# A new table of places for the side stages of a pipelined vision block on one Trainium2 core

## Chip, core and metric

The program runs on one core of one Trainium2 chip. The metric is the device time of one execution in microseconds (us). Engines: TensorE (PE, with its weight loads PEld), VectorE (DVE), ScalarE (ACT), GpSimd (POOL) and SyncE (SP), which issues the DMAs. Each engine works through its own instructions in program order and waits at semaphores for the others.

## What is computed

128 images of 64 x 64 x 4 become 65 tokens of 64 channels each. A token embedding and a class token come first, then a selective scan (state size 48) with a spectral feed-forward part, then a mixture of eight experts, top 2. Cut to what matters:

```python
h = concat([cls_tok, tok(x)])                      # 65 tokens per image
xm, res = split(ln(ln(layernorm(h))) @ w_in)
xc = silu(conv(xm))
delta = softplus(dt @ w_dt + b_dt)
xs = cumsum(dB_u * dA_cumsum, axis=1) / (dA_cumsum + 1e-12)
y = einsum('bldn,bln->bld', xs, Cm) + u * D        # 48 states n
x = x + (y * silu(res)) @ w_out
f = relu(ln(x) @ fc1_w * bn1_s + bn1_b)            # then rfft, complex mix, irfft, fc2
h = h + moe(layernorm(h))                          # router, gelu experts, top 2
```

## The kernel before, in words

The images are worked through in 8 blocks of 16. All blocks pass through `iteration(i, ip, pre, post)`, which every engine has in its own version. Iteration 0 and iteration 7 stand alone; the six between them run in a hardware loop of two iterations a turn.

An iteration has 48 steps, one for each scan step n of block i. A step is: DVE multiplies du by Bt in PSUM (L1095) and scans (L1104) into `xs`; ACT makes the factor `a` (Exp, L840) and `m` (Tanh, L849); POOL forms `wz` = xs times Ct (L592), then `m` = m times wz (L599); PE folds both into the sum `psY` (`add_w` of step n-2 and `add_z` of step n-3 are issued in step n). In steps 7, 15, 23, 31, 39 and 47 (`BOTH`) DVE does POOL's share itself, from PSUM (L1109, L1114, L1117). Below, "scan 5" is the scan of step 5, "w(2)" and "z(2)" PE's two additions for step 2.

The buffers tie the engines together. `xs` and `wz` have two slots: scan n waits for POOL's wz(n-2), and wz(n) waits until PE has added w(n-2). `m` has three slots: ACT's m(n) waits for PE's z(n-3). In every third step PE runs `pull_du`, which waits for the scan before it and lays out du for the next three steps; DVE's multiply waits for that.

Around this run some 150 **side stages**, each an entry in the four table strings EARLY, PRE, LATE and OWN: PRE prepares block i+1 (tokens `turn`, norms `ln0`, `ln2`, gates `res`, convolutions `cv0`, `cv1`, softplus `v0`, `v1`, `bc`, the reversed sum `dsum`), EARLY and LATE finish block i-1 (the last token `tail_*`, `yg*`, `proj`, `x1`, `hx`, the norm `ln3`, the spectral quarters `f0`, `dft0`, `mix0`, `fc20` to `fc23`, `idft`, `ln4`, then `logits`, `route*`, `hid*`, `gelu*`, `comb*`, `pick*`, `gate*`, `acc*`, `fin*`, `out_turn`), OWN belongs to block i. A number after the name is its turn: turn 3n, 3n+1 or 3n+2, written below as place n:0, n:1 or n:2.

`side_work_at` calls a stage where its turn comes. What a place means differs by engine:

- PE: n:0 is ahead of z(n-3), n:1 between it and pull_du with w(n-2), n:2 after w(n-2).
- DVE: n:0 is between multiply n and scan n, n:1 after scan n, n:2 after the extra work of a BOTH step.
- ACT: n:0 is ahead of a(n), n:1 between a(n) and m(n), n:2 after m(n).
- POOL: n:0 and n:1 are between wz(n) and m times wz, n:2 after it.

At the same place the order is that of the table's list. A stage's PE, ACT and DVE parts have entries of their own (`dft1` on PE, `dft1_out` on ACT), and the second waits for the first. A stage that waits holds up everything behind it on its engine. The prologue (block 0) and the epilogue (block 7) run the stages in list order without places.

Of the kernel before, what the change touches and what calls it, by code (L numbers as in the profile page):

```python
# [64 lines left out]
LATE = """ln3_c:13 ln3_s:16 ln3_v:16 ln3_r:16 ln3_d:17 f0:17 f0_out:21 dft0:25 dft0_out:25 mix0:26 mix0_out:28 fc20:30
    fc20_out:31 f1:34 f1_out:34 dft1:34 dft1_out:36 mix1:38 mix1_out:40 fc21:49 fc21_out:49 f2:51 f2_out:50
    dft2:52 dft2_out:54 mix2:54 mix2_out:56 fc22:58 fc22_out:58 f3:59 f3_out:59 dft3:60 dft3_out:60 mix3:60
    mix3_out:61 fc23:62 fc23_out:62 idft:64 hA:65 ln4_c:67 ln4_s:68 ln4_v:69 ln4_r:70 ln4_d:70 logits:71  # L70
    logits_out:71 hid0:71 hid0_out:71 route0:72 hid1:76 hid1_out:74 route1:72 hid2:78 hid2_out:78 route2:72
    hid3:78 hid3_out:81 route3:72 gelu0:81 pair_exp:84 route4:83 route5:83 comb0:82 comb0_out:91 comb1:93
    comb1_out:97 pick0:99 gate0:97 pick1:99 gate1:103 pick2:109 gate2:106 pick3:109 gate3:108 acc0_a:112
    acc0_b:115 fin0:118 hid4:115 hid4_out:118 hid5:116 hid5_out:119 hid6:121 hid6_out:122 hid7:123
    hid7_out:122 gelu1:127 pick4:127 gate4:127 pick5:129 gate5:127 pick6:129 gate6:130 pick7:135 gate7:133
    acc1_a:138 acc1_b:139 fin1:139 out_turn:142 out_out:143""".split()
# [1521 lines left out]
```

## Time and profile before

| | us |
|---|---|
| median of 3 runs | 2165.4 (2162.65 to 2174.58) |
| time of the profiled execution | 2159.96 |
| its span | 2158.1 |
| PE, DVE, ACT, POOL busy | 1493.9, 1709.1, 1389.7, 1674.6 |
| mean granted TensorE clock | 0.731 |

No engine is busy all the time. DVE (79% of the span) and POOL (78%) are close to each other, and the rest of the span is waiting. The chain of work that ended last is spread over DVE (34%), PE (20%), issue (17%), ACT (11%) and POOL (8%).

### The profile page before, as it was taken

Reading aid. Unit: us, or ns where it says so; the run is one execution under the profiler, and the core shown is the slowest. Engines: PE = TensorE matmul, PEld = TensorE weight load, DVE = VectorE, ACT = ScalarE, POOL = GpSimd, SP = SyncE. Lnnn points to the kernel's source line nnn. Section 1 sums busy time; section 2 is a strip of 40 time slices with the busy share of each in tenths; the row PEclk is TensorE's granted clock in tenths of the full one; section 3 lists DMA queues with packets and bytes.
Section 4 is the critical chain, followed back from the end, with each engine's and each line's share of the span. In section 5 each row is a group of like instructions: output and inputs, shape, how many; then the busy total and the mean of one; then the engine's idle time right before and its main releaser. Section 6 shows DMA issues by size and latency. Waiting matters only on the chain.

```text
span 2158.1 us, 33007 instructions
## 1 busy us (share of the span) xinstructions
PE 1493.9 (69%) x11822; PEld 729.9 (34%) x11822; DVE 1709.1 (79%) x1363; ACT 1389.7 (64%) x1882; POOL 1674.6 (78%) x789
## 2 busy tenths in 40 slices
PE   5375668757678576776678666876767766776675
PEld 3132114422344223442244322542234422332263
DVE  2579987899778996799868897789977999789902
ACT  3475557776587664875677664876658756676623
POOL 0489997979877886888879697797978888888910
PEclk8585558876797567886688666986678866785765
DMA  1724532434324432254414343244332543233200
GB/s 70 190 66 126 129 100 55 113 90 100 92 73 117 116 79 71 75 132 110 104 41 122 92 102 86 60 110 117 90 85 68 138 103 93 60 80 75 50 1 5
DMA packets 66847, 193.34 MB, mean 90 GB/s; under 512 B 14448, under 2 KB 22640, under 8 KB 66416
## 3 DMA queue, kind: packets, MB, share of 16 engines
q1 hardware_dynamic: 66672, 191.09, 35.4%
q8 instruction: 99, 1.62, 0.3%
q14 instruction: 76, 0.62, 0.1%
HBM read 172.96 MB, written 13.84 MB: 87 GB/s over the span
## 4 chain that ended last, share of the span: by engine, by line
DVE 34%; PE 20%; issue 17%; ACT 11%; POOL 8%; DMA 1%; DVEq 1%; POOLq 0%; SPq 0%; ACTq 0%
PE ps L1130 20%; DVE xs L1104 15%; DVE ps L1095 8%; POOL wz L592 3%; DVE ps L1104 3%; POOL m L599 3%; ACT m L849 2%; ACT a L840 2%; DVE ps L1114 2%; DVE m L1117 2%; DMA Ct<-bc_scratch 1%; DVE room L973 1%; ACT L644 1%; DVE room L1066 1%; POOL tail L562 1%
## 5 line engine op out<-in xcount | busy, mean ns | idle before, releaser
L592 POOL TENSOR_TENSOR wz<-xs,Ct 128x1024 f32<-128x1024 f32 x336 | 746.7, 2222 | 209.7 <-DVE xs L1104 151.9
L1104 DVE TENSOR_TENSOR_SCAN xs<-a,ps 128x1024 f32<-128x1024 f32 x336 | 768.0, 2286 | 139.5 <-POOL wz L592 70.4
L599 POOL TENSOR_TENSOR m<-m,wz 128x1024 f32<-128x1024 f32 x336 | 792.7, 2359 | 52.5 <-ACT m L849 22.3
L849 ACT ACTIVATE m<-dsum_t,eps_col,Ahalf 128x1024 f32<-128x1024 f32 x384 | 474.3, 1235 | 378.3 <-PE ps L1130 371.1
L1095 DVE TENSOR_TENSOR ps<-ps,Bt 128x1024 f32<-128x1024 f32 x384 | 472.4, 1230 | 37.2 <-issue 10.0
L840 ACT ACTIVATE a<-delta_t,Aneg 128x1008 f32<-128x1008 f32 x384 | 431.4, 1123 | 10.0 <-DMA delta_t<-delta_scratch 9.8
L1130 PE MATMUL ps<-m,pack 128*32 128x256 f32 x3072 | 333.4, 521 | 99.3 <-POOL m L599 96.1
L1130 PE MATMUL ps<-du,pack 32*128 32x512 f32 x512 | 205.6, 890 | 168.9 <-DVE xs L1104 144.4
L1130 PE MATMUL ps<-wz,pack 128*32 128x256 f32 x2688 | 284.9, 504 | 50.1 <-POOL wz L592 49.7
L1130 PE MATMUL ps<-room,pack 64*128 64x260 f32 (+5 forms) x1134 | 221.8, 469 | 63.5 <-ACT room L784 20.9
L1130 PEld LDWEIGHTS ps<-m,pack 128*32 128x32 f32 x3072 | 93.8, 135 | 272.9 <-POOL m L599 159.7
L1130 PEld LDWEIGHTS ps<-room,pack 128*128 128x128 f32 (+4 forms) x1134 | 120.5, 194 | 168.2 <-issue 59.0
L1130 PEld LDWEIGHTS ps<-wz,pack 128*32 128x32 f32 x2688 | 77.4, 130 | 231.6 <-issue 125.5
L1130 PEld LDWEIGHTS ps<-du,pack 32*128 32x128 f32 x512 | 50.8, 242 | 234.5 <-DVE xs L1104 189.4
L1104 DVE TENSOR_TENSOR_SCAN ps<-a,ps 128x1024 f32<-128x1024 f32 x48 | 110.2, 2296 | 8.6 <-ACT a L840 4.2
L824 ACT ACTIVATE x_end<-xs 128x16 f32<-128x16 f32 x336 | 73.6, 219 | 53.5 <-DVE xs L1104 50.7
L1114 DVE SCALAR_TENSOR_TENSOR ps<-m,ps 128x1024 f32<-128x1024 f32 x48 | 59.0, 1229 | 33.0 <-ACT m L849 31.3
L1130 PE MATMUL ps<-room,pick 24*128 24x260 bf16 x128 | 36.6, 392 | 50.4 <-DVE room L973 48.5
L784 ACT ACTIVATE room<-ps,pack 128x520 f32<-128x520 f32 x64 | 43.6, 684 | 37.5 <-PE ps L1130 37.4
L1130 PE MATMUL ps<-ln,pack 128*128 128x260 f32 x128 | 38.0, 422 | 41.9 <-ACT ln L640 30.2
L1130 PE MATMUL ps<-tokd,room 128*128 128x128 f32 x256 | 61.8, 404 | 4.7 <-DVE H L891 4.7
L1130 PEld LDWEIGHTS ps<-tokd,room 128*128 128x128 f32 x256 | 60.3, 329 | 8.3 <-issue 8.3
(192 smaller groups left out, 1729.7 us busy)
## 6 DMA issues: line engine op xcount, KB each, us to landing
delta_t<-delta_scratch SPq DMA_DIRECT2D x128, 520.0 KB, 4.7
dsum_t<-dsum_scratch SPq DMA_DIRECT2D x128, 520.0 KB, 6.4
Bt<-bc_scratch SPq DMA_DIRECT2D x24, 520.0 KB, 7.9
Ct<-bc_scratch SPq DMA_DIRECT2D x24, 520.0 KB, 7.9
room<-x_dram SPq DMA_DIRECT2D x16, 512.0 KB, 7.2
delta_scratch<-room SPq DMA_DIRECT2D x8, 520.0 KB, 7.1
dsum_scratch<-room SPq DMA_DIRECT2D x8, 520.0 KB, 2.8
bc_scratch<-room SPq DMA_DIRECT2D x8, 390.0 KB, 3.1
```

The lines of the kernel that those rows point to most:

```text
L562: pool.tensor_tensor(a_last[:, :, :], a_last[:, :, :], x_end[:, p, :, :], ALU.mult)\
L592: pool.tensor_tensor(img(wz[:, p, :], GRID), img(xs[:, p, :], GRID), head(Ct[:, ip, n % NG, :]), ALU.mult).then_inc(s["w_done"], 1)
L599: pool.tensor_tensor(m[:, n % 3, :], m[:, n % 3, :], wz[:, p, :], ALU.mult)\
L784: act.activation(two(hid[:, r % 4, :]), pair(r + 1, final(b))[:, :, 0:Q], ACT.Identity, bias=w("b1")[:, r % 4:r % 4 + 1]).then_inc(s["hid_ ...
L824: act.activation(x_end[:, p, n, :], xs[:, n % 2, GRID - 1::GRID], ACT.Copy, scale=2.0)\
L840: act.activation(a[:, n % 2, :, 1:GRID], img(delta_t[:, g % 2, :])[:, :, 1:GRID], ACT.Exp, scale=Aneg[:, n:n + 1]).then_inc(s["a_ready"], 1)
L849: act.activation(img(m[:, n % 3, :], GRID), head(dsum_t[:, g % 2, :]), ACT.Tanh, scale=Ahalf[:, n:n + 1], bias=eps_col[:, 3:4]).then_inc(s ...
L1095: dve.tensor_tensor(img(flat(x_banks(n)), GRID), img(flat(du_banks(n)), GRID), head(Bt[:, ip, n % NG, :]), ALU.mult)\
L1104: dve.tensor_tensor_scan(to, a[:, p, :, :].rearrange("p e l -> p (e l)"), flat(x_banks(n)), 0.0, ALU.mult, ALU.add).then_inc(s["x_done"], 1)
L1114: dve.scalar_tensor_tensor(flat(x_banks(n)), m[:, n % 3, :], 1.0, flat(x_banks(n)), ALU.add, ALU.mult)\
L1117: dve.tensor_tensor(img(m[:, n % 3, :], GRID), img(flat(x_banks(n)), GRID), head(Ct[:, ip, n % NG, :]), ALU.mult).then_inc(s["once_done"], 1)
L1130: return pe.matmul(o, lhsT, rhs, start=start, stop=stop, skip_group_check=True)
```

## The change

Only the numbers in the four strings change; names, their order in the lists and all other code stay. The core of the diff:

```diff
-EARLY = """yg3:3 tail_ax:0 tail_x:0 tail_z:0 tail_y:9 yg_last:12 proj:13 x1:15 hx:8 hx_b:16""".split()
+EARLY = """yg3:1 tail_ax:0 tail_x:0 tail_z:0 tail_y:5 yg_last:7 proj:13 x1:15 hx:8 hx_b:16""".split()
-    cv0_t:39 cv0_u:39 cv1_a:42 cv1_b:42 cv1_t:43 cv1_u:41 v0:45 v0_abs:44 v1:46 v1_abs:46 v_exp:46 v0_rnd:43
-    v0_err:44 v0_log:44 v0_sum:44 v0_du:45 bc0:48 bc0_out:46 v1_rnd:46 v1_err:45 v1_log:45 v1_sum:45
-    v1_du:47 bc1:49 bc1_out:51 dsum:55 d_last:63""".split()
+    cv0_t:39 cv0_u:38 cv1_a:41 cv1_b:41 cv1_t:43 cv1_u:41 v0:46 v0_abs:46 v1:47 v1_abs:48 v_exp:48 v0_rnd:46
+    v0_err:47 v0_log:47 v0_sum:47 v0_du:47 bc0:50 bc0_out:49 v1_rnd:46 v1_err:47 v1_log:48 v1_sum:50
+    v1_du:52 bc1:52 bc1_out:51 dsum:60 d_last:58""".split()
-LATE = """ln3_c:13 ln3_s:16 ln3_v:16 ln3_r:16 ln3_d:17 f0:17 f0_out:21 dft0:25 dft0_out:25 mix0:26 mix0_out:28 fc20:30
-    fc20_out:31 f1:34 f1_out:34 dft1:34 dft1_out:36 mix1:38 mix1_out:40 fc21:49 fc21_out:49 f2:51 f2_out:50
+LATE = """ln3_c:13 ln3_s:16 ln3_v:16 ln3_r:17 ln3_d:18 f0:22 f0_out:24 dft0:26 dft0_out:27 mix0:30 mix0_out:32 fc20:33
+    fc20_out:32 f1:34 f1_out:36 dft1:37 dft1_out:37 mix1:38 mix1_out:39 fc21:39 fc21_out:40 f2:42 f2_out:43
-OWN = """yg0:40 yg1:75 tail_U:78 tail_A:81 tail_dBu:105 tail_a:131 yg2:114""".split()
+OWN = """yg0:40 yg1:76 tail_U:79 tail_A:82 tail_dBu:82 tail_a:141 yg2:114""".split()
```

Of the part not shown, these moves are spoken of below: `ln0_x` 19 to 21, `ln0_d` 23 to 24, `ln2_d` 25 to 27, `res1` 34 to 32, `pair_exp` 84 to 85, `gate5` 127 to 129, `acc1_b` 139 to 140, `out_turn` 142 to 140; `fin1` 139 to 140.

**PE in steps 1 to 3 of an iteration.** The rows with `u_last` and `tail` are `tail_y`, that with `du` is `pull_du`, `wz` is w(0), `m` a z. Before:

```order
L1130 MATMUL ps<-m,pack 32x256 x4
L1500 ISA
L1130 MATMUL ps<-du,pack 128x512 x2
L1510 REGISTER_ALU
L1130 MATMUL ps<-u,diagD 32x256 x4
L1476 REGISTER_ALU
L1130 MATMUL ps<-wz,pack 32x256 x4
L1412 REGISTER_ALU
L1130 MATMUL ps<-u_last,diagD 32x4 x16
L1130 MATMUL ps<-tail,pack 32x12 x64
```

and now:

```order
L1130 MATMUL ps<-m,pack 32x256 x4
L1412 REGISTER_ALU
L1130 MATMUL ps<-u_last,diagD 32x4 x16
L1130 MATMUL ps<-tail,pack 32x12 x64
L1500 ISA
L1130 MATMUL ps<-du,pack 128x512 x2
L1510 REGISTER_ALU
L1130 MATMUL ps<-u,diagD 32x256 x4
L1476 REGISTER_ALU
L1130 MATMUL ps<-wz,pack 32x256 x4
```

`tail_y` has moved ahead of `pull_du`, of the u times diagD matmuls and of w(0).

**PE in steps 13 and 14.** The row with `w_conv` is the second convolution (`cv1_a`, `cv1_b`), `fc2s` is `fc21`, `bias` and `fc1s` are `f2`, the `m` row after them is z(11). Before:

```order
L1130 MATMUL ps<-m,pack 32x256 x4
L1476 REGISTER_ALU
L1130 MATMUL ps<-wz,pack 32x256 x4
L1130 MATMUL ps<-room,w_conv 128x260 x8
L1130 MATMUL ps<-m,pack 32x256 x4
L1500 REGISTER_ALU
L1130 MATMUL ps<-du,pack 128x512 x2
```

and now:

```order
L1130 MATMUL ps<-fc2s,room 66x64 x4
L1130 MATMUL ps<-m,pack 32x256 x4
L1476 REGISTER_ALU
L1130 MATMUL ps<-wz,pack 32x256 x4
L1130 MATMUL ps<-room,w_conv 128x260 x8
L1130 MATMUL ps<-bias,ones 65x512
L1130 MATMUL ps<-fc1s,room 65x128 x4
L1130 MATMUL ps<-m,pack 32x256 x4
L1500 REGISTER_ALU
L1130 MATMUL ps<-du,pack 128x512 x2
```

`fc21` and `f2` have come in ahead of z(10) and z(11).

**DVE in steps 14 and 15.** L962 are the roundings `v0_rnd` and `v1_rnd`, which wait for ACT's Exp in `v_exp`. Before:

```order
L1104 SCALAR_TENSOR_TENSOR xs<-a,ps 128x1024
L962 TENSOR_SCALAR room<-room 128x520
L1095 TENSOR_TENSOR ps<-ps,Bt 128x1024
L1104 SCALAR_TENSOR_TENSOR ps<-a,ps 128x1024
L962 TENSOR_SCALAR room<-room 128x520
L1109 TENSOR_SCALAR x_end<-ps 128x16
```

and now:

```order
L1095 TENSOR_TENSOR ps<-ps,Bt 128x1024
L1104 SCALAR_TENSOR_TENSOR ps<-a,ps 128x1024
L962 TENSOR_SCALAR room<-room 128x520 x2
L1109 TENSOR_SCALAR x_end<-ps 128x16
```

Both roundings now stand behind scan 15.

## Rows read from the trace of the kernel before

**Rows 1.** Page, part 5: line, engine, op, count, busy and mean ns, idle before.

```profile
L592 POOL TENSOR_TENSOR wz<-xs,Ct 128x1024 f32<-128x1024 f32 x336 | 746.7, 2222 | 209.7 <-DVE xs L1104 151.9
L1104 DVE TENSOR_TENSOR_SCAN xs<-a,ps 128x1024 f32<-128x1024 f32 x336 | 768.0, 2286 | 139.5 <-POOL wz L592 70.4
L599 POOL TENSOR_TENSOR m<-m,wz 128x1024 f32<-128x1024 f32 x336 | 792.7, 2359 | 52.5 <-ACT m L849 22.3
```

**Rows 2.** Busy time by stretch: length, engines with counts, granted clock, DMA share, GB/s.

```profile
1333.00:1342.00 9.00, 5.36 (x188) 3.22 (x184) 4.72 (x6) 3.63 (x4) 8.84 (x5) 0.50 0.02 4
...
1398.00:1412.00 14.00, 9.61 (x81) 4.63 (x81) 8.55 (x7) 12.92 (x19) 13.32 (x7) 1.00 0.34 77
...
1322.00:1572.00 250.00, 180.88 (x1464) 89.14 (x1468) 212.01 (x166) 172.00 (x234) 209.94 (x97) 0.75 0.36 90
```

**Rows 3.** Timeline of PE, steps 2 to 4: start, duration, form, idle before.

```profile
1328.21 2.08 PE L1130 MATMUL ps<-du,pack 32*128 32x512 f32 x4 [10.06 <-DVE xs L1104]
1330.22 1.08 PE L1130 MATMUL ps<-u,diagD 128*32 128x256 f32 x8
...
1333.23 1.24 PE L1130 MATMUL ps<-tail,pack 128*32 128x12 f32 x78
1336.45 0.87 PE L1130 MATMUL ps<-tail,pack 128*32 128x12 f32 x49 [1.97 <-issue]
...
1341.86 3.74 PE L1130 MATMUL ps<-gate,w_out_half 32*64 32x260 f32 x32 [1.19 <-DVE gate L1026]
```

**Rows 4.** Timeline of POOL in the same steps.

```profile
1330.46 2.20 POOL L573 TENSOR_TENSOR tail<-tail,Ct 128x768 f32<-128x768 f32 x1
...
1339.50 2.17 POOL L592 TENSOR_TENSOR wz<-xs,Ct 128x1024 f32<-128x1024 f32 x1
...
1347.58 1.29 POOL L579 TENSOR_TENSOR hx<-H,x 128x520 f32<-128x520 f32 x1 [3.48 <-ACT x L799]
```

**Rows 5.** Timeline of PE, steps 6 to 14.

```profile
1356.05 7.73 PE L1130 MATMUL ps<-tokd,room 128*128 128x128 f32 x32
...
1397.83 2.02 PE L1130 MATMUL ps<-room,w_conv 64*128 64x260 f32 x16
1399.79 0.64 PE L1130 MATMUL ps<-m,pack 128*32 128x256 f32 x8
```

**Rows 6.** Timeline of ACT, steps 12 to 15.

```profile
1394.22 1.24 ACT L849 ACTIVATE m<-dsum_t,eps_col,Ahalf 128x1024 f32<-128x1024 f32 x1 [3.35 <-PE ps L1130]
...
1409.12 1.07 ACT L765 ACTIVATE room<-room 128x1040 f32<-128x1040 f32 x1
```

**Rows 7.** Timeline of DVE, steps 13 to 35.

```profile
1400.57 0.42 DVE L997 TENSOR_TENSOR gate<-ps,gate 128x256 f32<-128x256 f32 x1 [0.33 <-PE ps L1130]
...
1403.96 2.29 DVE L1104 TENSOR_TENSOR_SCAN xs<-a,ps 128x1024 f32<-128x1024 f32 x1
1410.23 0.99 DVE L962 TENSOR_SCALAR room<-room 128x520 f32<-128x520 f32 x1 [3.98 <-ACT room L765]
...
1429.24 4.27 DVE L988 TENSOR_TENSOR_SCAN room<-room,not_last 128x1040 f32<-128x1040 f32 x1
...
1455.00 1.23 DVE L1114 SCALAR_TENSOR_TENSOR ps<-m,ps 128x1024 f32<-128x1024 f32 x1 [1.10 <-ACT m L849]
...
1477.08 2.11 DVE L1066 TENSOR_SCALAR room<-room 65x16 f32<-65x16 f32 x1
...
1512.81 1.57 DVE L1018 TENSOR_TENSOR tail<-ps,Bt 128x768 f32<-128x768 f32 x1
```

**Rows 8.** Timeline of POOL, steps 15 to 18.

```profile
1411.30 1.29 POOL L400 TENSOR_TENSOR room<-room 128x520 f32<-128x520 f32 x1 [0.37 <-DVE room L962]
...
1431.28 4.21 POOL L592 TENSOR_TENSOR wz<-xs,Ct 128x1024 f32<-128x1024 f32 x1
```

**Rows 9.** All instructions that read not_last: durations min/median/max, first and last start.

```profile
L988 DVE TENSOR_TENSOR_SCAN room<-room,not_last x8: 2310/4240/4267, 66.3 to 1680.6; 128x1040 f32<-128x1040 f32 x8
```

**Rows 10.** Timeline of DVE, step 42.

```profile
1548.20 0.70 DVE L973 TENSOR_TENSOR room<-ps,room 128x520 f32<-128x520 f32 x1 [0.70 <-PE ps L1130]
```

More of the change, by code:

```diff
@@ L56 @@
 QSTEPS = DST // 4
-EARLY = """yg3:3 tail_ax:0 tail_x:0 tail_z:0 tail_y:9 yg_last:12 proj:13 x1:15 hx:8 hx_b:16""".split()
-PRE = """pads:0 turn:19 h_out:22 ln0_c:23 ln0_s:23 ln0_v:23 ln0_r:24 ln0_d:23 ln0_x:19 ln2_c:26 ln2_s:25 ln2_v:26
-    ln2_r:25 ln2_d:25 ln2_a:25 res0:28 res0_t:29 res0_g:30 res1:34 res1_t:34 res1_g:33 cv0_a:36 cv0_b:37
-    cv0_t:39 cv0_u:39 cv1_a:42 cv1_b:42 cv1_t:43 cv1_u:41 v0:45 v0_abs:44 v1:46 v1_abs:46 v_exp:46 v0_rnd:43
-    v0_err:44 v0_log:44 v0_sum:44 v0_du:45 bc0:48 bc0_out:46 v1_rnd:46 v1_err:45 v1_log:45 v1_sum:45
-    v1_du:47 bc1:49 bc1_out:51 dsum:55 d_last:63""".split()
@@ L67 @@
-LATE = """ln3_c:13 ln3_s:16 ln3_v:16 ln3_r:16 ln3_d:17 f0:17 f0_out:21 dft0:25 dft0_out:25 mix0:26 mix0_out:28 fc20:30
-    fc20_out:31 f1:34 f1_out:34 dft1:34 dft1_out:36 mix1:38 mix1_out:40 fc21:49 fc21_out:49 f2:51 f2_out:50
[L69 to L76, printed above, removed]
@@ L77 @@
-OWN = """yg0:40 yg1:75 tail_U:78 tail_A:81 tail_dBu:105 tail_a:131 yg2:114""".split()
+EARLY = """yg3:1 tail_ax:0 tail_x:0 tail_z:0 tail_y:5 yg_last:7 proj:13 x1:15 hx:8 hx_b:16""".split()
+PRE = """pads:2 turn:19 h_out:22 ln0_c:22 ln0_s:23 ln0_v:22 ln0_r:23 ln0_d:24 ln0_x:21 ln2_c:26 ln2_s:25 ln2_v:26
+    ln2_r:25 ln2_d:27 ln2_a:27 res0:28 res0_t:28 res0_g:28 res1:32 res1_t:33 res1_g:33 cv0_a:37 cv0_b:37
+    cv0_t:39 cv0_u:38 cv1_a:41 cv1_b:41 cv1_t:43 cv1_u:41 v0:46 v0_abs:46 v1:47 v1_abs:48 v_exp:48 v0_rnd:46
+    v0_err:47 v0_log:47 v0_sum:47 v0_du:47 bc0:50 bc0_out:49 v1_rnd:46 v1_err:47 v1_log:48 v1_sum:50
+    v1_du:52 bc1:52 bc1_out:51 dsum:60 d_last:58""".split()
@@ new lines @@
+LATE = """ln3_c:13 ln3_s:16 ln3_v:16 ln3_r:17 ln3_d:18 f0:22 f0_out:24 dft0:26 dft0_out:27 mix0:30 mix0_out:32 fc20:33
+    fc20_out:32 f1:34 f1_out:36 dft1:37 dft1_out:37 mix1:38 mix1_out:39 fc21:39 fc21_out:40 f2:42 f2_out:43
+    dft2:46 dft2_out:46 mix2:51 mix2_out:52 fc22:54 fc22_out:55 f3:57 f3_out:57 dft3:57 dft3_out:57 mix3:57
+    mix3_out:58 fc23:59 fc23_out:60 idft:59 hA:62 ln4_c:66 ln4_s:67 ln4_v:67 ln4_r:68 ln4_d:69 logits:71
+    logits_out:71 hid0:73 hid0_out:74 route0:72 hid1:75 hid1_out:75 route1:72 hid2:75 hid2_out:77 route2:72
+    hid3:77 hid3_out:79 route3:72 gelu0:79 pair_exp:85 route4:83 route5:83 comb0:82 comb0_out:89 comb1:94
+    comb1_out:96 pick0:94 gate0:99 pick1:101 gate1:101 pick2:102 gate2:102 pick3:103 gate3:105 acc0_a:109
+    acc0_b:112 fin0:114 hid4:112 hid4_out:117 hid5:117 hid5_out:120 hid6:119 hid6_out:120 hid7:121
+    hid7_out:121 gelu1:127 pick4:125 gate4:128 pick5:127 gate5:129 pick6:130 gate6:130 pick7:133 gate7:134
+    acc1_a:136 acc1_b:140 fin1:140 out_turn:140 out_out:143""".split()
```

## The prediction, made before the changed kernel was run

> **What bounds the kernel now.** I read the page's part 5 first, then the busy time by stretch, then the timelines of one iteration of the six alike. POOL needs 2.2 + 2.4 us for a step that it takes part in and DVE 3.7 (a 2.3 us scan and its multiply) [rows 1], but in every eighth step DVE does POOL's share and needs 6.4 (its two extra operations are as long as the multiply, 1.2 us each). So eight steps cost each of them about 32.3 us, and an iteration without side work about 194 us. It takes 250.0, with DVE busy 212.0 and POOL 209.9 [rows 2]. The difference is side work that one of the two must do itself, and some 38 us in which DVE waits, because a chain of side stages or PE's queue is late. Only these waits can be won or lost: the counts of all instructions stay. So I follow one iteration (1322 to 1572 us) stage by stage in the new order, with the durations of the rows, and note how far each scan stands from where it stands now. Durations under 2 us that have no row of their own (a norm's copy, `dft1`, `tail_a`) are read from the same timeline.
>
> **Steps 1 to 5: +1.9.** POOL's last tail product ends at 1332.7 [rows 4], and `tail_y` waits for it, now on PE ahead of `pull_du`, of the u matmuls and of w(0). PE stands still until 1332.7, then `tail_y` takes until 1337.3 (two rows with 2.0 us of missing issue between them), and only then come the three that are done before it today: 2.0 + 0.9 + 0.9 us (a group of eight 256-column matmuls lasts 1.1 and the next begins 0.9 later) [rows 3]. w(0) ends at 1341.1, so wz(2) moves from 1339.5 to 1341.2 [rows 4]. z(0), w(1) and z(1) follow at 0.9 each, and `proj` begins at 1343.7, not at 1341.9 [rows 3]. It frees `x1`, then `hx`, for which POOL already waits 3.5 us [rows 4], then wz(3) and scan 5: all 1.9 later. Ends: 0, if PE's clock is up by then (0.6 us a group as in [rows 5]), and 3.8, if all three count in full. I take 1.9, since the granted clock there is 0.50 [rows 2].
>
> **Steps 5 to 7: -1.9.** `f0` (1.5 us, and a wait for DVE's `ln3_d`) stood ahead of the 7.7 us of `turn` on PE [rows 5] and now comes after. `turn` can start when z(3) is through, which POOL allows at 1355.4 (hx + wz + m from 1349.5) [rows 1, 4]. That is the old start, so `h_out` and everything up to the BOTH step 7 is back on the old time.
>
> **Steps 8 and 9: +1.5.** `f0` and its copy now stand between `ln0` and `ln2`: PE reaches `ln2_c` 1.1 us later (f0 in, dft0 out), and ACT copies `dft0_out` (0.4) ahead of a(9). Moving `ln0_x` behind m times wz(6) gives POOL 2.3 us that it doesn't need there. Ends 0 and 1.5.
>
> **Steps 10 to 14: +3.1.** (a) ACT takes `fc20_out` at 10:2, but PE does `fc20` after `res1`: +0.7 at scan 11. (b) At 12:1 ACT stands between a(12) and m(12) until PE has done 16 convolution matmuls (2.0) [rows 5] and `dft1` (1.1). Today m(12) already waits 3.4 us for z(9) behind the first half of that convolution [rows 6], and `cv0_t`, `mix1_out` and a(13) wait behind it: +1.1. (c) `yg0` needs z(11), which today follows the second convolution at once [rows 5, 7]. Now `fc21` (with its wait for `mix1_out`) and `f2` (1.5) stand in the same queue: +1.3. Scan 14 comes 4.6 us later than now. Ends: 0, if ACT and PE pass each other without waiting, and 5.
>
> **Steps 14 to 16: -1.3.** Today the Exp of `v_exp` ends 6.2 us after scan 14's start, and DVE stands 4.0 us before the first rounding with scan 15 behind it [rows 6, 7]. `v_exp` moves one step on, behind `v1` at 15:2; its Exp ends 8.1 us after scan 14, that is 6.5 us later than now. But scan 15 goes ahead, and DVE waits only 2.3. Scan 16: +3.3.
>
> **Steps 16 to 23: +1.4.** POOL's eight softplus operations (11 us in either order) start with that Exp, 6.5 us later than now [rows 8]. From there POOL has no gap until step 22. DVE reaches scan 19 level with today, as `dsum` no longer stands at step 18. Then it comes at step 20: 4.3 us, where it takes 2.3 alone [rows 7, 9], and the wz beside it takes 4.2, where its like takes 2.2 [rows 1, 8]: one of them stands while the other runs. I keep 4.3 and a stretched wz, and scans 20 to 23 then wait for POOL: +4.7 at scan 23. The Trainium skill (SBUF — State Buffer, Who interferes with whom) says that a VectorE instruction with two SBUF inputs and a GpSimd one that reads SBUF exclude each other for the whole instruction, whichever begins first. By that rule the price depends on who begins first at step 20, the rows agree with the exclusion, and the sum would be the same, as scan 20 waits for that wz in both orders.
>
> **Steps 23 to 28: -1.4 and +0.6.** In step 23 m(23) and `ln4` are in time for L1114, which waits 1.1 us now [rows 7], and `hid0` leaves. In step 27 `tail_dBu` (1.6) comes in from step 35, and `yg1` costs 0.3 more behind the scan. Against that the first routing operation takes 2.1 us now, although it writes 16 columns [rows 7], since it meets POOL's m times wz; in the new order POOL has run dry by then: about -1.9, with the other shifts -0.5 to +0.9. Ends 0 and 2.5.
>
> **Steps 32 to 44: -2.0.** `tail_dBu` leaves step 35 (1.3 net), and `gate5` comes behind a multiply, so its 0.7 us of waiting goes [rows 7, 10]. **Steps 46 to 0: +0.5:** `acc1_b`, `fin1` and `tail_a` (0.8 us) now stand in a row ahead of a(47). The DMAs of `bc`, `delta` and `dsum` leave SP some 5 to 9 us later, but the loads that they gate are asked for again only from step 21 on, so I cost that at 0; on SP they hold back only each other.
>
> **Sum.** 1.9 - 1.9 + 1.5 + 3.1 - 1.3 + 1.4 - 1.4 + 0.6 - 2.0 + 0.5 = +2.4 us in each of six iterations, 14.4. Iteration 0 has no spectral stages but the later `v_exp` (+1), iteration 7 no `turn` to absorb the 1.9 (+2). Prologue and epilogue keep their order. Together +17: the profiled execution's 2160.0 becomes 2177, and from the median of 2165.4 it is 2182.
>
> **Rivals.**
> *Faster.* The waits of steps 8 to 14 are hidden and only the gains stay: scan 14 is then level, the Exp 1.9 late, scan 16 at -1.4, scan 23 at 0, the end of the iteration at -2.3. With an iteration 0 and 7 that gain as little, -16: 2150. For it: the moves in steps 14, 27, 35 and 43 take away waits that the timeline shows. Against it: three waits of ACT for PE within four steps, each behind matmuls with a known duration.
> *Level.* Half of both: `tail_y` costs nothing, because its 2.0 us of missing issue go while PE waits [rows 3], and the rest nets to the half us that is left: 2168.
> *Much slower.* PE now waits longer in steps 1, 10 to 13 and 16. If its clock falls there, a group of eight matmuls takes 1.1 us, as in [rows 3], not 0.6, as in [rows 5]. On about 11 us of side matmuls in steps 9 to 14 that is +9, about half of it on the path: +6.9 an iteration, 2165 + 44 = 2209. It decides from the point at which PE's waits in steps 10 to 13 bring the clock from the level of 2.4 GHz to that of 1.2. The Trainium skill (TensorE: Matmul & The Clock Gate, HAM oscillation — how this bites in real kernels) says that idle gaps between bursts bring the clock back down; by it this rival is the forecast, at 2209. I give it little, since steps 13 and 14 run at a granted clock of 1.00 although PE is idle there for 4.4 of 14.0 us [rows 2].
>
> **Numbers.** A measurement of this kernel can tell about 0.5%, 11 us, from no change. Forecast (2172 to 2195) 0.37, much slower 0.13, level 0.22, faster 0.28. So slower by over 0.5% 0.50, within 0.5% 0.22, faster 0.28. Predicted 2182; the range 2146 to 2208 leaves out some 0.14 below and 0.06 above.
>
> **What would show it.** Right: PE idle until `tail_y` and `pull_du` after it, with scan 3 some 3.5 us later from scan 0; `turn` no later than now from scan 0; ACT idle at 12:1 before `dft1_out`; DVE idle before `yg0` of 2 us or more; POOL without a gap from the softplus to step 22; `dsum` again over 4 us; L1066 short. Wrong: scan 14 within 1 us of its old distance from scan 0 (then it is the faster rival), or PE groups of 1.1 us in steps 10 to 14 (then the much slower one). The sum fails as a whole if an iteration differs by more than 3 us from 252.4, as then a wait that I did not follow ends last.

## The result, and the profile after

| | before | after |
|---|---|---|
| median | 2172.5 (2162.7 to 2174.6, 8 runs) | 2151.5 (2142.3 to 2162.2, 8 runs) |
| time of the profiled execution | 2160.0 | 2156.7 |
| its span | 2158.1 | 2154.9 |
| the same kernel profiled once more: time | 2172.9 | 2164.7 |
| mean granted clock, first and second profile | 0.731, 0.716 | 0.709, 0.703 |

The ratio is 0.991, 95% interval 0.988 to 0.994: the change makes the kernel 21 us faster, where 17 us slower was predicted. The four profiled executions don't show the 21 us by themselves: the first of before is 12 us under its median (2171.7 in a later set of 21 runs), and both of after are 5 and 13 us over 2151.5. On average they show before and after 6 us apart. So the profiles serve below for stretches, and the runs for sums.

The groups of part 5 that answer to [rows 1], of after: DVE's idle time ahead of the scan is shorter (139.5 to 114.1) and POOL's ahead of wz longer (209.7 to 238.9).

```profile
L592 POOL TENSOR_TENSOR wz<-xs,Ct 128x1024 f32<-128x1024 f32 x336 | 742.3, 2209 | 238.9 <-DVE xs L1104 164.3
L1104 DVE TENSOR_TENSOR_SCAN xs<-a,ps 128x1024 f32<-128x1024 f32 x336 | 767.8, 2285 | 114.1 <-ACT a L840 64.1
L599 POOL TENSOR_TENSOR m<-m,wz 128x1024 f32<-128x1024 f32 x336 | 796.4, 2370 | 53.3 <-ACT m L849 23.8
```

The distances between scans, means of the six iterations alike, in us:

| from scan to scan | before (two profiles) | after (two profiles) | predicted | difference of the means |
|---|---|---|---|---|
| 0 to 5 | 29.3, 29.3 | 28.5, 28.7 | +1.9 | -0.7 |
| 5 to 7 | 9.5, 9.5 | 8.2, 8.2 | -1.9 | -1.2 |
| 7 to 9 | 20.2, 20.2 | 21.2, 21.2 | +1.5 | +1.0 |
| 9 to 14 | 23.3, 23.0 | 27.2, 28.4 | +3.1 | +4.6 |
| 14 to 16 | 15.9, 15.7 | 12.2, 12.2 | -1.3 | -3.6 |
| 16 to 23 | 31.2, 33.3 | 34.2, 34.5 | +1.4 | +2.1 |
| 23 to 24 | 12.7, 13.4 | 10.8, 10.8 | -1.4 | -2.3 |
| 24 to 32 | 37.7, 37.7 | 38.2, 38.3 | +0.6 | +0.5 |
| 32 to 45 | 56.7, 56.9 | 55.6, 55.3 | -2.0 | -1.4 |
| 45 to the next 0 | 15.9, 15.8 | 16.1, 16.1 | +0.5 | +0.2 |

The differences add up to -0.8 us an iteration, where +2.4 was predicted. Iteration 0 is 1.5 us shorter (228.1 to 226.6, forecast +1), and iteration 7 takes 0.1 less from its scan 0 to its last (forecast +2).

**Steps 1 to 4.** PE's timeline of after, as [rows 3]. The start of the iteration is scan 0 at 1319.4.

```profile
1330.13 0.70 PE L1130 MATMUL ps<-u_last,diagD 128*32 128x4 f32 x30 [14.08 <-POOL tail L573]
...
1333.76 0.61 PE L1130 MATMUL ps<-tail,pack 128*32 128x12 f32 x29 [1.57 <-issue]
1334.30 2.08 PE L1130 MATMUL ps<-du,pack 32*128 32x512 f32 x4
1336.31 1.08 PE L1130 MATMUL ps<-u,diagD 128*32 128x256 f32 x8
...
1339.72 1.08 PE L1130 MATMUL ps<-m,pack 128*32 128x256 f32 x8
1340.73 2.03 PE L1130 MATMUL ps<-gate,w_out_half 32*64 32x260 f32 x32
```

`tail_y` stands ahead of `pull_du` as foreseen, and `proj` begins 21.3 us after scan 0, 1.5 later than before (19.8). But it takes 2.0 us, not 3.7 (in before one iteration of six had 2.0, in after all six): PE has had no gap for 7 us when it begins. What the order costs, the matmuls give back.

**Steps 11 to 14.** Busy time by stretch, from scan 11 to scan 14 of the six iterations; the third number from the end is the granted clock.

```profile
372.90:390.80 17.90, 16.14 (x145) 9.27 (x143) 12.08 (x10) 13.53 (x22) 16.79 (x8) 0.90 0.23 60
621.60:643.00 21.40, 19.64 (x150) 10.99 (x148) 12.16 (x10) 13.72 (x22) 16.97 (x8) 0.78 0.21 51
878.50:894.90 16.40, 14.64 (x145) 8.64 (x145) 12.13 (x11) 13.96 (x22) 16.09 (x8) 1.00 0.27 67
...
1385.70:1401.10 15.40, 13.64 (x141) 8.40 (x141) 12.17 (x10) 13.13 (x22) 15.08 (x8) 1.00 0.29 69
```

The same table of places gives 15.4 us at a clock of 1.00 and 21.4 at 0.78; before has 13.4 to 16.5 us here. ACT and DVE in a slow iteration of after:

```profile
1640.22 0.39 ACT L730 ACTIVATE room<-ps 128x264 f32<-128x264 f32 x1 [5.80 <-PE ps L1130]
1640.51 1.23 ACT L849 ACTIVATE m<-dsum_t,eps_col,Ahalf 128x1024 f32<-128x1024 f32 x1
...
1643.06 0.70 DVE L956 SCALAR_TENSOR_TENSOR u<-ps,room 128x520 f32<-128x520 f32 x1 [4.74 <-ACT ps L694]
...
1650.97 0.42 DVE L997 TENSOR_TENSOR gate<-ps,gate 128x256 f32<-128x256 f32 x1 [3.68 <-PE ps L1130]
```

The first row and the last are the two waits of the prediction, ACT at 12:1 for `dft1` and DVE ahead of `yg0`; between them `cv0_u` (L956) waits for ACT's `cv0_t`, which stands behind `dft1_out`. In a full-clock iteration the two are 2.20 and 1.96 us, at half clock 5.8 and 3.7: here the "much slower" rival exists, in three or four iterations of six. The clock was not set by any run, so that the waits grow because of it is read from neighbouring iterations of one program.

**Steps 14 to 16.** DVE of after, as [rows 7]:

```profile
1656.97 2.30 DVE L1104 TENSOR_TENSOR_SCAN ps<-a,ps 128x1024 f32<-128x1024 f32 x1
1660.70 0.77 DVE L962 TENSOR_SCALAR room<-room 128x520 f32<-128x520 f32 x2 [1.44 <-ACT room L765]
1661.39 0.17 DVE L1109 TENSOR_SCALAR x_end<-ps 128x16 f32<-128x16 f32 x1
```

The stand of 4.0 us ahead of the first rounding is 1.4, and the two roundings take 0.77 us together where they took 0.99 and 1.01, since POOL is idle when the first begins.

**Steps 18 to 20.** DVE, PE and ACT of after. `bias` and `fc1s` are `f3`, the first `pack,tail` (65x66) is `dft3`, the second (66x65) with `hx` is `idft`, L988 is `dsum`.

```profile
1673.48 1.97 PE L1130 MATMUL ps<-fc1s,room 64*65 64x128 f32 x8
1676.13 1.97 PE L1130 MATMUL ps<-pack,tail 65*128 65x66 f32 x8 [0.68 <-ACT tail L726]
...
1679.70 2.29 DVE L1104 TENSOR_TENSOR_SCAN xs<-a,ps 128x1024 f32<-128x1024 f32 x1 [3.31 <-ACT a L840]
...
1683.16 4.23 DVE L988 TENSOR_TENSOR_SCAN room<-room,not_last 128x1040 f32<-128x1040 f32 x1
1683.64 1.99 PE L1130 MATMUL ps<-pack,tail 66*128 66x65 f32 x16 [0.55 <-ACT tail L743]
1685.47 1.87 PE L1130 MATMUL ps<-hx,pack 128*128 128x260 f32 x4
1687.31 2.25 DVE L1104 TENSOR_TENSOR_SCAN xs<-a,ps 128x1024 f32<-128x1024 f32 x1
```

`dsum` takes its 4.2 us again. But `idft` now runs on PE while DVE is in it, and DVE goes from it to scan 20 without a wait. The wait of 3.3 us ahead of scan 19 is for ACT, which stands ahead of a(19) until PE has done `dft3`.

**Steps 20 to 24 of before,** second profile, the same view by stretch, and DVE and PE there. In the first profile four of the six had a clock of 0.80 to 0.86 and took 24.1 to 24.6 us.

```profile
423.30:450.30 27.00, 24.37 (x172) 14.33 (x164) 20.75 (x26) 19.64 (x32) 17.53 (x8) 0.68 0.50 119
...
1444.50:1473.50 29.00, 26.47 (x174) 14.47 (x172) 20.74 (x26) 19.59 (x32) 17.58 (x8) 0.65 0.46 109
```

```profile
1448.36 3.68 PE L1130 MATMUL ps<-pack,tail 66*128 66x65 f32 x16
1450.72 2.29 DVE L1104 TENSOR_TENSOR_SCAN xs<-a,ps 128x1024 f32<-128x1024 f32 x1 [2.54 <-ACT a L840]
1451.84 2.04 PE L1130 MATMUL ps<-hx,pack 128*128 128x260 f32 x4
...
1455.69 2.29 DVE L1104 TENSOR_TENSOR_SCAN xs<-a,ps 128x1024 f32<-128x1024 f32 x1 [1.42 <-ACT a L840]
```

And of after:

```profile
677.10:700.00 22.90, 20.14 (x139) 9.62 (x140) 20.70 (x26) 17.83 (x23) 17.93 (x8) 0.65 0.63 164
...
1435.20:1458.20 23.00, 18.55 (x159) 8.23 (x160) 20.70 (x27) 20.08 (x25) 17.92 (x8) 0.82 0.65 163
```

In before `idft` stands open here: at half clock it takes 5.5 us on PE and DVE waits 2.5 and 1.4, and the stretch is 24 to 29 us by the clock. In after it is gone from here, and the stretch is 23.0 us at 0.65 and at 0.82 alike, in five iterations of six. In the sixth (26.1 us in the first profile, 25.4 in the second) DVE still waits 3.3 or 2.7 us for PE behind `idft`: there the 4.2 us of `dsum` are too short to hide it.

### The profile page after: what moved, and what is told of

It reads as the page before. It is cut to its first block, busy times and chain, and to the rows that moved or that the text cites. A ratio compares the mean times of both kernels' runs of the same rounds, so it can differ in the third digit from the quotient of the medians.

```text
span 2154.9 us, 33007 instructions
## 1 busy us (share of the span) xinstructions
PE 1492.3 (69%) x11822; PEld 736.9 (34%) x11822; DVE 1691.8 (79%) x1363; ACT 1387.1 (64%) x1882; POOL 1674.1 (78%) x789
## 4 chain that ended last, share of the span: by engine, by line
PE 30%; DVE 24%; issue 14%; POOL 14%; ACT 13%; DMA 3%; DVEq 0%; SPq 0%; POOLq 0%; ACTq 0%
PE ps L1130 30%; DVE xs L1104 9%; DVE ps L1095 6%; POOL wz L592 5%; POOL m L599 4%; ACT m L849 3%; DVE ps L1104 2%; ACT a L840 2%; DVE ps L1114 2%; DVE m L1117 2%; DMA Ct<-bc_scratch 1%; ACT L644 1%; POOL tail L573 1%; DVE room L973 1%; ACT ln L646 1%
## 5 line engine op out<-in xcount | busy, mean ns | idle before, releaser
L592 POOL TENSOR_TENSOR wz<-xs,Ct 128x1024 f32<-128x1024 f32 x336 | 742.3, 2209 | 238.9 <-DVE xs L1104 164.3
L1104 DVE TENSOR_TENSOR_SCAN xs<-a,ps 128x1024 f32<-128x1024 f32 x336 | 767.8, 2285 | 114.1 <-ACT a L840 64.1
L1095 DVE TENSOR_TENSOR ps<-ps,Bt 128x1024 f32<-128x1024 f32 x384 | 472.8, 1231 | 51.4 <-PE ps L1130 21.2
L1130 PEld LDWEIGHTS ps<-m,pack 128*32 128x32 f32 x3072 | 101.7, 138 | 257.3 <-POOL m L599 146.4
L1130 PEld LDWEIGHTS ps<-room,pack 128*128 128x128 f32 (+4 forms) x1134 | 115.7, 193 | 185.8 <-issue 60.4
L1104 DVE TENSOR_TENSOR_SCAN ps<-a,ps 128x1024 f32<-128x1024 f32 x48 | 110.2, 2296 | 12.8 <-ACT a L840 9.2
L1114 DVE SCALAR_TENSOR_TENSOR ps<-m,ps 128x1024 f32<-128x1024 f32 x48 | 59.0, 1229 | 28.9 <-ACT m L849 27.2
L1130 PE MATMUL ps<-pack,tail 65*128 65x66 f32 (+1 forms) x360 | 55.7, 310 | 9.1 <-ACT tail L726 4.8
```

What stands on the lines that cost most here:

```text
L592: pool.tensor_tensor(img(wz[:, p, :], GRID), img(xs[:, p, :], GRID), head(Ct[:, ip, n % NG, :]), ALU.mult).then_inc(s["w_done"], 1)
L1095: dve.tensor_tensor(img(flat(x_banks(n)), GRID), img(flat(du_banks(n)), GRID), head(Bt[:, ip, n % NG, :]), ALU.mult)\
L1104: dve.tensor_tensor_scan(to, a[:, p, :, :].rearrange("p e l -> p (e l)"), flat(x_banks(n)), 0.0, ALU.mult, ALU.add).then_inc(s["x_done"], 1)
L1114: dve.scalar_tensor_tensor(flat(x_banks(n)), m[:, n % 3, :], 1.0, flat(x_banks(n)), ALU.add, ALU.mult)\
L1130: return pe.matmul(o, lhsT, rhs, start=start, stop=stop, skip_group_check=True)
```

## The experiments

The medians, and the ratios to before on the same chip with their 95% intervals. Differences of microseconds between runs are taken from the ratios below, times 2171 (so after stands at -20). The diffs of this section are cut to the entries that are spoken of; within a line, too, others are left out.

| run | what it is | us | ratio |
|---|---|---|---|
| e1 | before, tail_y early | 2168.7 | 1.000 (0.998 to 1.002) |
| e2 | after, tail_y late | 2150.3 | 0.991 (0.988 to 0.994) |
| e4 | before, steps 24 to 47 new | 2162.7 | 0.996 (0.994 to 0.998) |
| e6 | after, steps 24 to 47 old | 2163.4 | 0.996 (0.994 to 0.998) |
| e5 | after, softplus and spectral (14 to 23) old | 2163.7 | 0.997 (0.996 to 0.999) |
| e7 | before, softplus new | 2173.6 | 1.002 (0.999 to 1.004) |
| e15 | before, softplus new but dsum old | 2172.1 | 1.002 (1.000 to 1.003) |
| e12 | after, softplus old (spectral alone new) | 2191.6 | 1.008 (1.006 to 1.011) |
| e14 | after, dsum old | 2158.3 | 0.994 (0.992 to 0.996) |
| a2 | after again | 2150.1 | 0.990 (0.987 to 0.994) |
| e8 | after, dft1_out later | 2147.3 | 0.990 (0.986 to 0.993) |
| e10 | after, dft1_out, fc21, f2 later | 2149.8 | 0.990 (0.987 to 0.993) |
| e13 | after, dft1 first, f2 last | 2148.7 | 0.990 (0.987 to 0.994) |
| e11 | after, steps 5 to 14 old, fc21 and f2 later | 2135.5 | 0.984 (0.982 to 0.987) |

**The last token's product: e1 and e2.**

```diff
-yg3:3 tail_y:9 yg_last:12 pads:0
+yg3:1 tail_y:5 yg_last:7 pads:2
```

> The table of before, with only the four entries of the last token's product taken from after: yg3 3 to 1, tail_y 9 to 5, yg_last 12 to 7, pads 0 to 2. Theory (clock): with tail_y ahead, PE issues tail_y, du, u times diagD, w(0), z(0), w(1), z(1) in one row, its granted clock rises before proj begins, and proj takes 2.0 us where before takes 3.7; proj begins 1.5 later than in before (21.3 us after scan 0, before 19.8), ends level, and scan 5 comes 0.4 to 1 us earlier (28.8 after scan 0, before 29.2 or more). Whole kernel: about -6 us, 2166. Rival (order, as the prediction had it): proj stays at 3.7 us, scan 5 comes 1.9 later in each iteration: +13, 2185. Second rival: the earlier clock needs the rest of the new table; then this run shows proj at 3.7 us.

e2 is the same edit the other way, on after.

> The table of after, with only those four entries put back as in before (yg3:3 tail_y:9 yg_last:12 pads:0). Theory (clock): proj returns to 3.7 us at a granted clock of 0.5, scan 5 comes 29.2 us after scan 0 or later, and the kernel loses what it gained there: +6, 2158. Rival (order): without the product in the way scan 5 comes 1.9 earlier than in the prediction's sum and 0 to 1 earlier than in after: 2140 to 2151.

All matmuls of `proj`, minimum, median and maximum in ns, first in e1, then in e2:

```profile
L1130 PE MATMUL ps<-gate,w_out_half x256: 377/378/691, 327.8 to 2074.0; 32*64 32x260 f32 x128
```

```profile
L1130 PE MATMUL ps<-gate,w_out_half x256: 378/636/691, 327.3 to 2060.3; 32*64 32x260 f32 x128
```

The four entries alone switch `proj` between the two levels, in either table, so the clock theory holds for `proj`. It does not hold for the time: e1 is level with before and e2 with after. In the profile of e1 scan 5 comes 0.3 us earlier than in before, and steps 11 to 14 take 16.4 us, not 15: two of the six iterations have a clock of 0.74 and 0.75 there and take 19.3 and 19.2 us. The order theory's +1.9 is refuted too.

**The late half: e4 and e6.**

```diff
-hid0:71 hid1:76
+hid0:73 hid1:75
...
-yg1:75 tail_U:78 tail_A:81 tail_dBu:105 tail_a:131
+yg1:76 tail_U:79 tail_A:82 tail_dBu:82 tail_a:141
```

> The table of before, with only the entries of steps 24 to 47 taken from after (hid0 and all behind it in LATE, yg1, tail_U, tail_A, tail_dBu, tail_a). By the two profiles steps 24 to 28 take 0.4 us more and steps 32 to 45 1.1 less, so about -0.5 an iteration, -4 in all: 2168. Rival: the 21 us come mostly from here (the waits of the experts' stages that show in timed runs and not in the one profiled run of before): 2155 or less.

> The table of after, with the entries of steps 24 to 47 put back as in before. Theory: the late half is worth 1.3 us an iteration in steps 32 to 45 here too, as it was 7.6 us in the table of before: 2158 to 2161. Rival: steps 24 to 47 depend on where the half clock falls, and its worth here is 0 or has the other sign: 2146 to 2153.

Worth 9 us in the table of before and 12 in that of after; the theories had 4 and some 8. e4's profile has 20.1 us in place of 21.5 from scan 32 to 37 and 12.8 in place of 13.8 from 42 to 45, as after does against before, and e6's has the old 21.5 and 13.8.

**Softplus and spectral stages of steps 14 to 23: e5, e7, e12, e15, e14.** e5 puts both groups back:

```diff
-v0:46 v1:47 v_exp:48 v0_rnd:46
+v0:45 v1:46 v_exp:46 v0_rnd:43
...
-dsum:60 d_last:58 dft2:46
+dsum:55 d_last:63 dft2:52
...
-fc23:59 idft:59 hA:62
+fc23:62 idft:64 hA:65
```

> The table of after, with the softplus, bc, dsum and d_last stages and the spectral stages from dft2 to ln4 put back as in before (steps 14 to 23). Theory (port): the two roundings L962 meet POOL again and take 1.0 us each or more, and the stand of 4 us before them is back, so steps 14 to 24, which after does in 2.6 us less than before, return: +16, 2167. Rival (as the prediction had it): these steps are worth 1.3 us an iteration: +8, 2159. Second rival: the later softplus costs more in steps 16 to 23 than it gives in 14 to 16: faster than after.

14 us slower than after: in the table of after, most of the gain hangs on these two groups. Steps 14 to 16 take 15.9 us again. e7 moves only the first group, in the table of before:

```diff
-v0:45 v1:46 v_exp:46 v0_rnd:43
+v0:46 v1:47 v_exp:48 v0_rnd:46
...
-dsum:55 d_last:63
+dsum:60 d_last:58
```

> The table of before, with only the softplus, bc, dsum and d_last entries taken from after. Theory (softplus): the stand of 4.0 us before the first rounding and the roundings beside POOL go, steps 14 to 16 take 12.2 us instead of 15.7, steps 19 to 24 take no more than in after (30.6): about -13 us, 2157. Rival (clock): the gain lies in the spectral stages dft2 to ln4, which only in their new places keep steps 20 to 24 at 23.0 us whatever the granted clock is; then steps 20 to 24 still take 24 to 29 us here, dsum in step 20 adds its 3.9, and this run is level or slower: 2168 to 2176.

Steps 14 to 16 shrink from 15.7 to 11.6 us, and nothing is left of it: step 19 takes 9.7 us instead of 3.7, and steps 20 to 24 still 26.2 to 31.5. The run is level with before (0.999 to 1.004), and the softplus theory fell. e12 is the other corner, on after:

```diff
-v0:46 v1:47 v_exp:48 v0_rnd:46
+v0:45 v1:46 v_exp:46 v0_rnd:43
...
-dsum:60 d_last:58
+dsum:55 d_last:63
```

> The table of after, with only the softplus, bc, dsum and d_last entries put back as in before: the spectral stages dft2 to ln4 in their new places, dsum in step 18. With the run that puts both back (2164) and the run of softplus alone in the table before (level with it) it completes the square. Theory (overlap): the gain is that PE's dft3 and the product for hx lie under DVE's 4.2 us dsum in steps 19 and 20; either move alone gains little, and this run is at 2158 to 2166. Rival (spectral alone): the earlier spectral stages empty steps 20 to 24 of PE work by themselves: steps 20 to 24 at 23 us, and 2150 or less. Second rival (softplus alone): this run is level with the one that has both back, 2164, as all of the gain hangs on the softplus.

24 us slower than e5, and 18 slower than before: far out of every range given. DVE at scan 20 and in step 21. The multiply of step 21 waits for `pull_du`, which stands on PE behind `idft` and the product for `hx`, and scan 21 for ACT, which stood ahead of m(20) behind the same block:

```profile
1716.61 2.29 DVE L1104 TENSOR_TENSOR_SCAN xs<-a,ps 128x1024 f32<-128x1024 f32 x1 [0.28 <-ACT a L840]
1721.75 1.23 DVE L1095 TENSOR_TENSOR ps<-ps,Bt 128x1024 f32<-128x1024 f32 x1 [2.85 <-PE ps L1130]
1725.04 2.29 DVE L1104 TENSOR_TENSOR_SCAN xs<-a,ps 128x1024 f32<-128x1024 f32 x1 [2.06 <-ACT a L840]
```

PE's block is about as long as in after (1.99 and 1.96 us, 1.99 and 1.87 in after), and ACT waits for it as long (3.86 us ahead of m(20), 3.77 in after). The difference there is that DVE has no `dsum` to do meanwhile. e14 takes only that cover away, on after, and e15 gives the softplus move without it, on before:

```diff
-dsum:60
+dsum:55
```

> The table of after, with one entry changed: dsum 60 to 55, back in step 18 ahead of PE's dft3 and of the product for hx. Theory (overlap): steps 16 to 19 take 1 to 3 us more, step 19 falls from 7.6 to 4 to 6 us, and steps 20 to 24 grow by what dft3 and its successors now add openly; the sum of steps 16 to 24 is 1 to 3 us longer: +6 to +18, 2157 to 2169. Rival (place of dsum is indifferent): its 4.2 us and the 2 us that it adds to POOL's wz cost the same in step 18: 2151, steps 16 to 24 level.

> The table of before, with the softplus, bc and d_last entries of after, and dsum left at 55 (step 18). Theory (overlap): the stand before the roundings goes (steps 14 to 16 take 11.6 us instead of 15.7, 4.1 less), and what the softplus alone lost with dsum in step 20 (step 19 at 9.7 instead of 3.7) does not come: 2 to 4 us an iteration, -12 to -24 against before: 2148 to 2160. Rival: POOL, which starts its eight softplus operations later, gives the 4.1 us back in steps 16 to 20 whatever dsum does: level with before, 2166 to 2174.

e14 loses 8 us with one number: steps 16 to 19 and step 19 together are 1.6 to 2.0 us shorter than in after, but steps 20 to 24 take 27.7 us instead of 23.5 and 23.4 (means), with this wait of DVE for the work behind `idft`:

```profile
1437.36 1.23 DVE L1095 TENSOR_TENSOR ps<-ps,Bt 128x1024 f32<-128x1024 f32 x1 [4.43 <-PE ps L1130]
```

e15 is level with before, so the overlap theory's forecast of 12 to 24 us fell for this run. ACT and PE in step 19, and DVE's scan 20, show where the gain of steps 14 to 16 goes:

```profile
1431.64 0.96 ACT L776 ACTIVATE delta_last<-room,pack 128x16 f32<-128x16 f32 x4 [3.47 <-POOL room L413]
...
1433.76 0.64 PE L1130 MATMUL ps<-bias,ones 96*65 96x512 bf16 x1 [4.01 <-ACT tail L743]
...
1440.55 2.29 DVE L1104 TENSOR_TENSOR_SCAN xs<-a,ps 128x1024 f32<-128x1024 f32 x1 [5.32 <-ACT a L840]
```

In before `f3` and `dft3` run under `dsum` in step 18, at the full clock (1.1 us each). In e15 they come too late for it, through a meeting of two places that e7 shares and neither before nor after has. `d_last` (L776) has its new place 58, `fc22_out` (L743) its old one, 58 as well, and `d_last` is ahead of it in the list. ACT stands before `d_last` until POOL's last softplus operation is done, `fc22_out` waits behind it, and PE waits 4.0 us for `fc22_out` ahead of `f3` (the row with `bias`). From scan 16, `f3` begins after 17.2 us in e15 and 15.2 in e7, after 10 to 10.5 in before. In e15 `f3` and `dft3` so fall behind `dsum` and take 2.0 us each, ACT waits for them ahead of a(20), and DVE for ACT. In e7 `dsum` stands in step 20 and covers them but for 2.3 us, and `idft` comes open behind it. In after `fc22_out` is at 55, ahead of `d_last`. What softplus alone is worth in the table of before with `d_last` left at 63, no run shows.

So two chains of side stages, `f3` to `mix3` and `fc23` to `idft`, want cover, and there is one `dsum`. In after it covers the second, and the first costs 3.3 us ahead of scan 19.

The means of the six iterations, in us, put the moves side by side:

| run | softplus | spectral | dsum in step | 14 to 16 | 16 to 24 |
|---|---|---|---|---|---|
| before, two profiles | old | old | 18 | 15.9, 15.7 | 43.9, 46.7 |
| e7 | new | old | 20 | 11.6 | 50.6 |
| e15 | new | old | 18 | 11.6 | 50.3 |
| e5 | old | old | 18 | 15.9 | 44.8 |
| e12 | old | new | 18 | 15.9 | 47.3 |
| e14 | new | new | 18 | 12.2 | 47.7 |
| after, two profiles | new | new | 20 | 12.2, 12.2 | 45.0, 45.3 |

The softplus move takes 3.7 to 4.3 us out of steps 14 to 16 wherever it is made. With the spectral stages in their new places steps 16 to 24 don't take it back: e14 and e12 differ by it alone and lie 30 us apart, of which steps 14 to 16 are 22. The spectral move by itself costs 2.5 us in steps 16 to 24 (e12 against e5, 15 of the 24 us), and `dsum` in step 20 gives 2.4 to 2.7 of it back (after against e14).

**Steps 5 to 14: e8, e10, e13, e11.** e8 changes `dft1_out`, e10 also `fc21` and `f2`, e13 the order on PE:

```diff
-dft1:37 dft1_out:37 fc21:39 fc21_out:40 f2:42 f2_out:43
+dft1:37 dft1_out:38 fc21:39 fc21_out:40 f2:42 f2_out:43
+dft1:37 dft1_out:38 fc21:42 fc21_out:42 f2:45 f2_out:45
+dft1:36 dft1_out:37 fc21:40 fc21_out:41 f2:44 f2_out:44
```

> The table of after, with one entry changed: dft1_out 37 to 38, so that ACT copies it behind m(12) and not ahead of it. In after ACT waits ahead of that copy for PE, 2.2 us at the full clock and 5.8 at half, and steps 11 to 14 take 15.3 to 21.5 us. Theory (wait): steps 11 to 14 shrink by 1.1 us in iterations at the full clock and by up to 4 at half: -6 to -15 us against after, 2137 to 2146. Rival (queue): mix1 and fc21 on PE then wait for the later copy, z(10) and the second convolution stand behind them, and scan 14 is where it was: 2151. Clock rival: the phases of the half clock move elsewhere and the change can't be told from its own working: anything within 6 us of 2151.

> The table of after, with dft1_out at 38, fc21 and fc21_out at 42, f2 and f2_out at 45: both waits of steps 11 to 14 that the prediction named (ACT for dft1, z(11) behind f2) are gone. Theory (order): steps 11 to 14 take 13.4 to 16.5 us as in before, 3 less on average than in after, steps 14 to 16 rise by at most 1.4 as f2 now stands there: -10 to -18 us, 2133 to 2142. Rival: f2 in step 15 holds up z(12) and v0, and what is gained in steps 11 to 14 is lost in 14 to 16: 2151.

> The table of after, with dft1 at 36 (ahead of z(9) and the first convolution on PE, so that ACT's copy at 12:1 finds it done), fc21 at 40 (behind z(10)), fc21_out at 41, f2 and f2_out at 44 (behind w(12)). Theory (wait): ACT's 2.2 us ahead of the copy and DVE's 2.0 ahead of yg0 go, and m(12) waits for z(9) alone as in before: steps 11 to 14 take 13.4 to 15 us at the full clock, 3 us less an iteration on average: 2133 to 2142. Rival (clock): PE's stretches at half clock fall elsewhere, another segment grows by as much, and it stays within 4 us of 2151, as the two other shifts of these stages did (2147 and 2150).

In their profiles steps 11 to 14 take 16.1, 16.0 and 16.6 us on average (19.0 and 20.2 in after), but the medians are only 1 to 4 us better, inside the intervals, where the theories of all three had more (2133 to 2146). Half-clock iterations remain (18.3 to 19.3 us), and steps 20 to 24 lose some. I count them as undecided. e11 puts the whole group back, but for `fc21` and `f2`: they go to 42 and 45, not to their old 49 and 51, so that they stay ahead of `dft2`:

```diff
-ln0_x:21 res1:32
+ln0_x:19 res1:34
...
-f0:22 dft0:26 mix0:30 fc20:33
+f0:17 dft0:25 mix0:26 fc20:30
...
-dft1:37 fc21:39 f2:42
+dft1:34 fc21:42 f2:45
```

> The table of after, with the entries of steps 5 to 14 put back as in before (ln0, ln2, res, cv0, cv1, ln3, f0, dft0, mix0, fc20, f1, dft1, mix1), and fc21 and fc21_out at 42, f2 and f2_out at 45 so that they still come ahead of dft2. Theory (wait): steps 5 to 9 stay at 29.6 us, steps 11 to 14 return from 15.3 to 21.5 us to 13.4 to 16.5: 3 us an iteration, 2130 to 2140. Rival (clock): f2 in step 15 and the half clock elsewhere take it back: within 4 us of 2151.

14 us faster than after and 34 faster than before, the best version of the study. From scan 11 to scan 14, a fast iteration and the slowest:

```profile
870.40:885.80 15.40, 14.81 (x142) 8.02 (x142) 12.09 (x11) 11.86 (x21) 15.09 (x8) 1.00 0.30 71
...
1615.10:1631.50 16.40, 16.40 (x142) 8.77 (x142) 12.37 (x11) 12.05 (x21) 16.09 (x8) 0.90 0.27 67
```

No iteration falls to a clock of 0.78, and steps 14 to 16 keep their gain (11.9 us).

**Each kernel once more: before and after.**

> The kernel before once more, unchanged, for a second profile. Its profiled execution had taken 2160.0 us at a mean granted clock of 0.731, its timed runs have a median of 2170 at 0.713 to 0.727. Theory (clock): in this profile more of the six iterations have the granted clock low (0.62 to 0.68) in steps 20 to 24 and take 27 to 29 us there instead of 24.1, and its time is nearer to 2170. Rival: the segments are as in the first profile and the time differs by something spread evenly.

> The kernel after once more, unchanged, for a second profile and a narrower interval. Theory (clock): its steps 20 to 24 again take 22.9 to 23.1 us in most iterations whether the granted clock there is 0.65 or 0.82, steps 11 to 14 again 15.3 to 21.5 us with the clock, and the median is within 4 us of 2151. Rival: the first profile was a lucky one, as that of before was, and steps 20 to 24 take 26 us in most iterations.

The clock theory holds for before: all six iterations have the low clock in steps 20 to 24 and take 27.0 to 28.9 us, and the execution is 13 us longer. In after five of six take 23.0 us there; its long stretch is steps 11 to 14 (21.3 us in four iterations).

## Why the prediction was wrong

Two terms of the sum were mis-sized, steps 1 to 5 and steps 14 to 16, and in steps 16 to 24 an overlap and a wait were left out. The late half is worth -9 by the runs (e4). Then steps 0 to 5 and 14 to 23 give -25 (e11 against e4) and steps 5 to 14 cost +14 (after against e11). Taken the other way round, steps 0 to 14 cost +3 (e5 against e4) and steps 14 to 23 give -14 (after against e5): 11 us belong to neither part by itself. Steps 0 to 5 are worth 0 alone (e1, e2). The prediction's terms for the same parts, times six, are -5 for the late half, +11 for the product, -8 for steps 14 to 23, and +16, with +3 for the first and last iteration, where the profiles show -1.5 and 0.

- **Steps 1 to 5, +1.9: mis-sized, measured -0.7 in the profiles and 0 in the runs.** The order came as predicted and `proj` begins 1.5 later. That the clock would be up by then was named as the end "0"; I took 1.9 because the old stretch had 0.50. The new order closes PE's gaps ahead of `proj`, so the old stretch was no evidence. This term alone is 11 us of the miss in the runs.
- **Steps 5 to 7, -1.9, and 8 and 9, +1.5: right in direction, somewhat large** (-1.2 and +1.0).
- **Steps 10 to 14, +3.1: right in place, +4.6 in the profiles.** Both waits (b) and (c) are there, DVE's ahead of `yg0` with the 2 us named (1.96 at the full clock). (a) is not on the path: steps 9 to 11 take 0.1 us more. The excess is the half clock in some iterations. For steps 5 to 14 as a whole the forecast +16 stands against 14 in the runs beside the new steps 14 to 23, and against about 3 beside the old ones.
- **Steps 14 to 16, -1.3: mis-sized, measured -3.6,** 14 us in six iterations. The Exp ends 7.5 us after scan 14, not 8.1, and DVE waits 1.4, not 2.3. The roundings lose 1.2 us since POOL is idle when they begin. That only waits could be won, as the prediction had it, left this out.
- **Steps 16 to 23, +1.4, and 23, -1.4: the step that failed in its mechanism.** The sum of both was forecast as 0 and is -0.2 in the means of the profiles (+1.1 against the first of before, -1.4 against the second). That this is near is luck: two misses cancel. I followed `dsum` and POOL and charged `dsum` in full. I did not follow the spectral stages, which moved with it. `f3` and `dft3` lost their cover, and scan 19, forecast level, comes with a wait of 3.3 us, so that steps 16 to 19 lose 1.0 us and not 3.3. `fc23` and `idft` stood open in steps 20 and 21 and now lie under `dsum`: e14 takes the cover away and loses 8 us. With steps 14 to 16 the part is worth 14 us (after against e5) to 25 (e11 against e4), not 8.
- **Steps 24 to 0, -0.9 together: right, somewhat small** (-0.7 in the profiles, -9 and -12 us in the runs, 1.5 to 2 an iteration). L1066 fell to 0.17 us, as forecast.
- **The base.** I added the difference to a profiled execution at a clock of 0.731. A second one at 0.716 took 13 us longer, with 17 more in steps 20 to 24 and a little less elsewhere: before was more exposed to the clock than the rows I had showed. The iteration that I followed took 250.0 us, where the six of before take 248 to 259 (252.5 and 254.8 on average). So the sign of 252.4 us could not tell: after has 252.1 and 253.7.
- **The rivals.** "Faster" gave the right time (2150) for the wrong reason: the waits of steps 8 to 14 are not hidden. "Much slower" is real for steps 11 to 14 and was outweighed.

Open: what decides which iterations get the half clock in steps 11 to 14; where the 11 us between the two ways of counting lie; and why both profiled executions of after lie above its median, so that the profiles show 6 of the 21 us. No run fixed the clock.
